# A macaron block with two mixture-of-experts layers: expert results summed in DRAM by accumulating scatters instead of gathered and combined on chip

## The edit

For each layer a DRAM tensor holds the sum of each token. In layer 0 it starts as a copy of the input, in layer 1 chunks of x are written to it after attention. The gates are stored to DRAM too, and for each chunk of slots GpSimd gathers the gates of its rows. ScalarE multiplies the result with them as it copies it from PSUM, in two activations. GpSimd then scatters the two halves with an adding DMA, each of which waits until the one before has landed; the first stands ahead of the slot loads and of the weight split, the second behind them. Empty slots go to 128 spare rows. After layer 0 the sums are loaded as x; at the end they are copied to the output in one DMA from DRAM to DRAM. The combining on VectorE, ScalarE and GpSimd is gone.

```diff
-    results = nc.dram_tensor("expert_results", (K * TOKENS, D), F32, kind="Internal").ap()
+    sums = [nc.dram_tensor(f"token_sums{n}", (TOKENS + P, D), F32, kind="Internal").ap() for n in range(2)]
+    gates_d = [nc.dram_tensor(f"token_gates{n}", (P * K * T, 1), F32, kind="Internal").ap() for n in range(2)]
...
+            def store_gates(layer):
+                sp.wait_ge(gates_ready, layer + 1)
+                sp.dma_start(gates_d[layer].rearrange("(p n) a -> p (n a)", p=P),
+                             half_gate[:].rearrange("p k t -> p (k t)")).then_inc(gates_stored, 16)
 
             for r in range(CH):
                 store_xn(r)
                 if r == 3:
                     sp.wait_ge(keyT_psum, 2 * KT)
                     load_weights(0)
+            store_gates(0)
             experts(0)
             sp.wait_ge(w_split, E * PIECES)
+            for b in range(2):
+                sp.wait_ge(slot_stored[b], 32 * (LAYER_CHUNKS // 2) + 32)
+            for c in range(CH):
+                sp.dma_start(x[:, CT * c:CT * (c + 1), :], sums_v[0][c]).then_inc(x_back[c], 16)
             load_weights(0)
-            for c in range(2):
-                load_results(0, c)
-            for c in range(CH + 3):
-                if c + 2 < CH:
-                    load_results(0, c + 2)
-                if c >= 3:
-                    store_xn(CH + c - 3)
+            for c in range(CH):
+                sp.wait_ge(att_added, c + 1)
+                sp.dma_start(sums_v[1][c], x[:, CT * c:CT * (c + 1), :]).then_inc(sums_stored, 16)
+                store_xn(CH + c)
+            store_gates(1)
             experts(1)
-            for c in range(4):
-                load_results(1, c)
-            for c in range(CH):
-                sp.wait_ge(combined, T + DVE_TILES * (c + 1))
-                sp.wait_ge(pool_combined, c + 1)
-                sp.dma_start(out_v[c], x[:, CT * c:CT * (c + 1), :]).then_inc(out_stored, 16)
-                if c + 4 < CH:
-                    load_results(1, c + 4)
-            sp.wait_ge(out_stored, 16 * CH)
+            for b in range(2):
+                sp.wait_ge(slot_stored[b], 32 * LAYER_CHUNKS + 32)
+            sp.dma_start(out_flat.rearrange("(a r) d -> a (r d)", a=4 * P),
+                         sums[1][0:TOKENS, :].rearrange("(a r) d -> a (r d)", a=4 * P)).then_inc(out_copied, 16)
+            sp.wait_ge(out_copied, 16)
...
                 def load_slots(i, q):
 
-                    pool.wait_ge(cur_ready, i * 4 + copies[0])
+                    pool.wait_ge(cur_ready, i * 6 + copies[0])
                     if not isinstance(i, int) or i or q >= 2:
                         pool.wait_ge(tp_done, i * PAIR + (layer * LAYER_CHUNKS + q - 1))
                     pool.sem_inc(pool_step, 1)
                             out=slot_in[q % 2][:, s, :], out_offset=None, in_=xnorm,
                             in_offset=bass.IndirectOffsetOnAxis(ap=cur_in[:, q // CPE % 2, n:n + 1], axis=0)).then_inc(slot_loaded[q % 2], 16)
 
-                def store_slots(i, q):
-
-                    pool.wait_ge(cur_ready, i * 4 + copies[0])
-                    pool.wait_ge(result_copied, i * PAIR + (layer * LAYER_CHUNKS + q + 2 + 1))
+                def load_gates(i, q):
+
+                    pool.wait_ge(cur_ready, i * 6 + copies[0])
                     pool.sem_inc(pool_step, 1)
                     for s in range(SL):
                         n = q % CPE * SL + s
                         nc.gpsimd.indirect_dma_start(
-                            out=results, out_offset=bass.IndirectOffsetOnAxis(ap=cur_out[:, q // CPE, n:n + 1], axis=0),
-                            in_=slot_out[q % 2][:, s, :], in_offset=None,
-                            bounds_check=K * TOKENS - 1, oob_is_err=False).then_inc(slot_stored[q % 2], 16)
+                            out=slot_gate[:, q % 2, s:s + 1], out_offset=None, in_=gates_d[layer],
+                            in_offset=bass.IndirectOffsetOnAxis(ap=cur_gate[:, q // CPE % 2, n:n + 1], axis=0)).then_inc(gate_loaded[q % 2], 16)
+
+                def store_slots(i, q, sl):
+
+                    if sl == 0:
+                        pool.wait_ge(cur_ready, i * 6 + copies[0])
+                        pool.wait_ge(result_copied, i * PAIR + (layer * LAYER_CHUNKS + q + 2 + 1))
+                        pool.wait_ge(slot_stored[(q + 1) % 2], i * (32 * PAIR // 2) + 32 * (layer * LAYER_CHUNKS // 2 + (q - 1) // 2 + 2))
+                    else:
+                        pool.wait_ge(slot_stored[q % 2], i * (32 * PAIR // 2) + 32 * (layer * LAYER_CHUNKS // 2 + q // 2 + 1) + 16)
+                    pool.sem_inc(pool_step, 1)
+                    n = q % CPE * SL + sl
+                    nc.gpsimd.indirect_dma_start(
+                        out=sums[layer], out_offset=bass.IndirectOffsetOnAxis(ap=cur_out[:, q // CPE, n:n + 1], axis=0),
+                        in_=slot_out[q % 2][:, sl, :], in_offset=None, compute_op=ALU.add).then_inc(slot_stored[q % 2], 16)
 
                 def pair(i, last):
                     for q in range(PAIR):
                             copy_rows(cur_out, rows_out, b, i * 2 + b)
                         if j == CPE - 4 and not (last and b == 1):
                             copy_rows(cur_in, rows_in, 1 - b, i * 2 + (b + 1))
+                        if j == CPE - 3 and not (last and b == 1):
+                            copy_rows(cur_gate, rows_gate, 1 - b, i * 2 + (b + 1))
+                        store_slots(i, q, 0)
                         if not (last and q + 4 >= PAIR):
                             load_slots(i, q + 4)
                         if j < PIECES and not (last and b == 1):
 
                             split(1 - b, i * 2 + (layer * E + b + 1), j)
-                        store_slots(i, q)
-
-                pool.wait_ge(rows_ready, 2 * layer + 1)
+                        store_slots(i, q, 1)
+                        if not (last and q + 2 >= PAIR):
+                            load_gates(i, q + 2)
...
                 copy_rows(cur_in, rows_in, 0, 0)
                 for q in range(4):
                     load_slots(0, q)
-                pool.wait_ge(rows_ready, 2 * (layer + 1))
+                pool.wait_ge(rows_ready, 3 * (layer + 1))
+                copy_rows(cur_gate, rows_gate, 0, 0)
+                pool.wait_ge(gates_stored, 16 * (layer + 1))
+                for q in range(2):
+                    load_gates(0, q)
+                if layer == 1:
+                    pool.wait_ge(sums_stored, 16 * CH)
...
             pool.wait_ge(zeros_ready, 1)
-            part = K * TOKENS // 4
-            for n in range(4):
-                pool.dma_start(results[n * part:(n + 1) * part, :].rearrange("(p a r) d -> p a (r d)", p=P, r=CT),
-                               zeros.unsqueeze(1).broadcast_to([P, part // (P * CT), CT * D])).then_inc(slot_stored[n % 2], 16)
+            part = TOKENS // 2
+            for n in range(2):
+                pool.dma_start(sums[0][n * part:(n + 1) * part, :].rearrange("(a r) d -> a (r d)", a=2 * P),
+                               x_flat[n * part:(n + 1) * part, :].rearrange("(a r) d -> a (r d)", a=2 * P)).then_inc(slot_stored[n], 16)
+                pool.dma_start(sums[n][TOKENS:TOKENS + P, :], zeros[:, 0:D]).then_inc(slot_stored[n], 16)
...
-            for c in range(CH):
-                t = CT * c + DVE_TILES
-                pool.wait_ge(scaled, c + 1)
-                link(nc.gpsimd.tensor_tensor(x[:, t, :], x[:, t, :], results_at(1, c, 0)[:, DVE_TILES, :], ALU.add))
-                nc.gpsimd.tensor_tensor(x[:, t, :], x[:, t, :], results_at(1, c, 1)[:, DVE_TILES, :], ALU.add).then_inc(pool_combined, 1)
...
                         act_e.wait_ge(slot_stored[q % 2], i * (32 * PAIR // 2) + 32 * (layer * LAYER_CHUNKS // 2 + q // 2 + 1))
-                        nc.scalar.copy(slot_out[q % 2], bank[4 + q % 2][:].rearrange("p (s d) -> p s d", s=SL)).then_inc(result_copied, 1)
+                        act_e.wait_ge(gate_loaded[q % 2], i * (32 * PAIR // 2) + 32 * (layer * LAYER_CHUNKS // 2 + q // 2 + 1))
+                        for sl in range(SL):
+                            ins = nc.scalar.activation(slot_out[q % 2][:, sl, :], bank[4 + q % 2][:, sl * D:(sl + 1) * D],
+                                                       ACT.Identity, scale=slot_gate[:, q % 2, sl:sl + 1])
+                        ins.then_inc(result_copied, 1)
...
-            for c in range(CH):
-                act_e.wait_ge(results_loaded[results_place(1, c)], results_count(1, c))
-                for k in range(K):
-                    u = results_at(1, c, k)[:, DVE_TILES, :]
-                    t = CT * c + DVE_TILES
-                    ins = nc.scalar.activation(u, u, ACT.Identity, scale=half_gate[:, k, t:t + 1])
-                ins.then_inc(scaled, 1)
...
-                link(nc.vector.tensor_scalar(row_f[:, 0, :], code, float(P), OUTSIDE, ALU.is_lt, ALU.mult))
```

(82 more changed lines are left out.)

## The computation

```python
x = x + 0.5 * moe(layernorm(x))
x = x + attention(layernorm(x), keys, values)   # gelu scores, divided by their norm
x = x + 0.5 * moe(layernorm(x))

def moe(x):                      # S = 4096, K = 2, E = 8, F = 512, C = 1280
    probs = softmax(x @ Wg); top_vals, top_idx = top_k(probs, K)
    loc = rank of the token within its expert;  keep = loc < C
    gates = top_vals * keep;  gates = gates / max(gates.sum(-1), 1e-9)
    a, g = split(slots_of_expert @ W_in);  out_e = (gelu(a) * g) @ W_out
    return (out_e[top_idx, loc] * gates).sum(over the two choices)
```

## Baseline

| | us |
|---|---|
| median of three runs | 1207.21 |
| lowest, highest | 1204.74, 1207.67 |
| span of the profiled execution | 1206.0 |
| TensorE busy | 1030.5 (85%) |
| VectorE busy | 842.2 (70%) |
| GpSimd busy | 618.2 (51%) |
| ScalarE busy | 466.1 (39%) |
| TensorE busy in 100 to 540 (experts of layer 0) | 391.5 |
| TensorE busy in 600 to 740 (attention) | 138.5 |
| TensorE busy in 800 to 1170 (experts of layer 1) | 362.8 |

### One profiled run, no edit

One profiled execution on the slowest core, in us unless ns is written; L12 is line 12 of the kernel. 1 busy time (PEld: TensorE's weight loads), 2 busy tenths in 40 slices (PEclk: granted clock), 3 DMA queues, 4 the chain that ended last, 5 costly groups with the idle time before them and its releaser, 6 DMA issues.

```text
span 1206.0 us, 21864 instructions
## 1 busy us (share of the span) xinstructions
PE 1030.5 (85%) x7922; PEld 995.6 (83%) x7922; DVE 842.2 (70%) x2108; ACT 466.1 (39%) x940; POOL 618.2 (51%) x607
## 2 busy tenths in 40 slices
PE   4655999999899999369999998369999999999950
PEld 3644999999899999358998897269999999999950
DVE  4887767578477775358788855758768768768538
ACT  4432333233233332056777775233333333333212
POOL 3444556466366563125455543446566556556323
PEclk9955999999899999779999999569999999999985
DMA  9722133132231311421120100212331232322129
GB/s 344 283 69 72 49 103 114 39 99 60 87 109 49 105 58 36 138 68 36 62 73 24 36 19 18 71 40 59 105 104 49 94 109 57 108 81 60 41 74 344
DMA packets 66502, 107.00 MB, mean 89 GB/s; under 512 B 8330, under 2 KB 51340, under 8 KB 66416
## 3 DMA queue, kind: packets, MB, share of 16 engines
q1 hardware_dynamic: 48944, 60.83, 15.2%
q0 software_dynamic: 17472, 45.00, 12.5%
HBM read 69.21 MB, written 41.94 MB: 92 GB/s over the span
## 4 chain that ended last, share of the span: by engine, by line
PE 72%; DVE 8%; issue 4%; DMA 2%; POOL 2%; ACT 2%; SPq 0%; DVEq 0%; POOLq 0%; ACTq 0%
PE bank L544 39%; PE bank L557 19%; PE bank L627 5%; PE bank L638 4%; PE bank L526 3%; DVE x L1035 3%; DVE w_hl L1108 1%; DMA io<-expert_results 1%; POOL oh_code L340 1%; PE bank L489 1%; DMA xn<-expert_results 1%; DVE w_hl L1083 1%; POOL w_hl L348 1%; DVE stats L870 1%; ACT xn L701 1%
## 5 line engine op out<-in xcount | busy, mean ns | idle before, releaser
L544 PE MATMUL bank<-xT,w_hl 128*128 128x256 f32 x3840 | 527.2, 288 | 12.0 <-issue 9.0
L544 PEld LDWEIGHTS bank<-xT,w_hl 128*128 128x128 f32 x3840 | 490.5, 195 | 13.1 <-issue 9.4
L746 ACT ACTIVATE act<-bank 128x256 f32<-128x256 f32 x320 | 122.9, 384 | 501.2 <-PE bank L544 501.2
L557 PE MATMUL bank<-w_hl,m_ring 128*128 128x256 f32 x1920 | 283.5, 284 | 1.8 <-issue 1.2
L368 POOL DMA_INDIRECT io<-normed_tokens,cur_in x160 | 157.0, 981 | 245.1 <-PE bank L526 192.4
L1011 DVE TENSOR_TENSOR act<-act,bank 128x256 f32<-128x256 f32 x320 | 133.4, 417 | 201.4 <-ACT act L746 201.4
L1015 DVE TENSOR_TENSOR m_ring<-act,m_ring 128x256 fp32r<-128x256 f32 x320 | 255.4, 798 | 10.9
L557 PEld LDWEIGHTS bank<-w_hl,m_ring 128*128 128x128 f32 x1920 | 254.2, 193 | 2.7 <-issue 1.8
L379 POOL DMA_INDIRECT expert_results<-io,cur_out x160 | 164.2, 1026 | 92.3 <-issue 92.3
L450 POOL TENSOR_TENSOR sqsum<-sqsum,sq 128x512 f32<-128x512 f32 x56 | 77.1, 1377 | 90.3 <-ACT sq L829 90.2
L348 POOL TENSOR_TENSOR w_hl<-w_raw,w_hl 128x768 fp32r<-128x768 f32 x64 | 119.2, 1865 | 0.6
(11 more groups left out here) (125 smaller groups left out, 890.8 us busy)
## 6 DMA issues: line engine op xcount, KB each, us to landing
w_raw<-in_L_ffn_W_in SPq DMA_DIRECT2D x16, 1024.0 KB, 5.2
io<-expert_results SPq DMA_DIRECT2D x24, 512.0 KB, 5.3
expert_results<-sqsum POOLq DMA_DIRECT2D x4, 2048.0 KB, 17.5
normed_tokens<-xn SPq DMA_DIRECT2D x16, 512.0 KB, 3.5
w_raw<-in_L_ffn_W_out SPq DMA_DIRECT2D x16, 512.0 KB, 7.0
x<-in_L_attn_inputs SPq DMA_DIRECT2D x8, 512.0 KB, 7.6
xn<-expert_results SPq DMA_DIRECT2D x8, 512.0 KB, 8.2
out_x<-x SPq DMA_DIRECT2D x8, 512.0 KB, 7.5
```

Of the source, the lines that this page charges most:

```text
L544: mm = nc.tensor.matmul(bank[s % 4][:, half * SW:(half + 1) * SW], w_in_hl[:, (q // CPE) % 2, a, kt, f0:f0 + P], xT[:, q % 2, c, kt, 0:SW] ...
L557: mm = nc.tensor.matmul(bank[4 + q % 2][:, sl * D:(sl + 1) * D], m_ring[:, s % 4, a, sl * P:(sl + 1) * P], w_out_hl[:, q // CPE, c, ft, :] ...
L746: nc.scalar.activation(m_act[:, s % 4, :], bank[s % 4][:, 0:SW], ACT.Gelu).then_inc(gelu_done, 1)
```

## On the chip

Change in run time: +14.5%.

| | before | after |
|---|---|---|
| median us | 1205.97 (4 runs, 1202.46 to 1207.67) | 1381.72 (4 runs, 1380.32 to 1383.37) |
| span of the profiled execution | 1206.0 | 1378.2 |
| mean granted clock of TensorE | 0.918 | 0.876 |
| GpSimd busy | 618.2 | 859.4 |

The ratio is 1.1455, with a 95% interval of 1.1428 to 1.1482: 14.6% slower. 1246 us was forecast, with 1290 us as the upper end. The indirect gathers and scatters are instructions of GpSimd and are part of its busy time.

What follows compares the result with a forecast made beforehand. TensorE was taken to bound both expert stages, with GpSimd sharing its period. 1207 + 67 for boundaries - 13 for the tail - 8 before attention = 1253, shaded to 1246 us, range 1208 to 1290.

Steps and rivals of the forecast that it cites:

- GpSimd ends the fourth weight split too late at 14 boundaries: Boundaries between experts: GpSimd's last weight split comes after TensorE needs it; about 4.8 us each, 67 us over 14.
- the first scatter, set ahead of slot loads and split, makes the split 3.0 us later than TensorE needs it: Expert boundary: loads start 4.3 us later because the scatter waits for the result copy; 1.3 us spare, TensorE waits 3.0 us.
- GpSimd's chunk takes 9.4 us and that GpSimd is 1.8 us behind at the fourth split: Expert chunks: gathers add 2.6 us to 6.65 us; about 9.4 us against TensorE's 9.07; three index copies of 0.25 us included in the lag.
- the landing of the first scatter hides behind loads and split: Within a chunk: about 4.5 us of loads and split cover the first scatter's landing, 2.6 us as a plain write.
- The clock was not in the sum: Whole kernel: the forecast sum, 1207 + 67 - 13 - 8 = 1253 us, had no term for TensorE's clock.
- 4.8 us: Expert boundaries: forecast cost of one boundary, 67 us over 14.
- the tail gives back about 13 us: After the last scatter: 39 us tail replaced by serial scatters, about 5 us later, and a DRAM copy of 12.5 or 25 us.
- the join of layer 0 and attention, and attention bound by TensorE, give 8 us together: Between layer 0 and attention: the 3.4 us combine and queued weights go, against a serial scatter; about 8 us saved.
- the time freed on VectorE brings nothing in attention: Attention: TensorE bounds it, so VectorE time freed there was claimed to give no gain.

## Afterwards

### Why the prediction was wrong

The main cause: GpSimd, which was busy half of the time, became what TensorE waits for in both expert stages. A chunk of 256 slots took GpSimd 10.9 to 11.8 us of nearly unbroken work where TensorE needs 9.07 us; it ended the last of the four splits of the next expert's weights 11.7 us too late in the mean at 14 boundaries between experts, 163.8 us in all. The same matmuls of the experts ran 23.6 us longer, as the granted clock behind each of these waits was 0.50 or 0.51, the 1.2 GHz level. With plain scatters in place of adding ones and without the gate gathers, and nothing else changed, the kernel took 1243.55 us and not 1381.72 us: 138 of the 176 us lay in what these two put into GpSimd's queue. With both scatters behind the slot loads and the split as before, as well, it took 1211.93 us; the kernel before takes 1205.97 us.

Point by point:

- That it would be slower, because GpSimd ends the fourth weight split too late at 14 boundaries: right. TensorE's wait list of the changed kernel names this one new wait, 14 times.
- That the first scatter, set ahead of slot loads and split, makes the split 3.0 us later than TensorE needs it: right in size. With this order alone changed in the kernel before, TensorE waited 39.9 us at 14 boundaries, 2.85 us each. But this was taken as the larger part of a boundary, and it was the smaller: that kernel took 1271.16 us, and the changed kernel with the order put back 1357.55 us.
- That GpSimd's chunk takes 9.4 us and that GpSimd is 1.8 us behind at the fourth split: this is the step that failed. The three chunks up to that split took 11.8, 11.8 and 10.9 us, and GpSimd was 7.3 us behind. Three terms were too small. An adding scatter was charged as the plain one, 1.0 us; it held GpSimd for 1.62 us, which is 3.7 us over the six scatters of three chunks, and with plain scatters alone the kernel took 1285.4 us. An index copy was charged 0.25 us; it took 0.21 us, and the next instruction waited some 0.9 us for it, so a chunk with one was 0.9 us longer, 1.8 us in all. The rest of a chunk was a little too short: with plain scatters and no index copy in it a chunk took 9.6 us and not 9.4 us. The two gathers, charged 2.6 us, were right. Each of these is small, but the lag is the difference of two nearly equal numbers, GpSimd's chunk and TensorE's, and it adds up: without the copies 0.3 us a chunk was forecast and 1.8 us came.
- That the landing of the first scatter hides behind loads and split: right for that pair, though the landing was 3.9 us and not the 2.6 us of a plain write. The forecast said nothing of the landing of the second, for which the first scatter of the next chunk waits. From start to start two adding scatters need 4.4 to 4.7 us, so where the gate gathers are gone the wait for the landing takes their place: with the gathers alone left out the chunks took 10.9 to 11.1 us and the kernel 1350.29 us. With nothing else in the queue two such scatters in each chunk would take 8.8 to 9.4 us, about the 9.07 us of TensorE.
- The clock was not in the sum. The same matmuls of the experts ran 23.6 us longer here, and 13.9 us longer with the order alone changed in the kernel before. The failed lag and this are most of the miss: 14 waits of 11.7 us and not 4.8 us are 97 us.
- That the tail gives back about 13 us: right in size, 11.6 us, and partly by luck, as two misses cancel. Three scatters and not two ran one after the other behind the last result copy, 4.4 to 4.7 us apart, where 5 us were charged for a series of two. The copy from DRAM to DRAM of 4.2 MB landed in 15.3 us, near the lower of the two bounds, 12.5 and 25 us.
- That the join of layer 0 and attention, and attention bound by TensorE, give 8 us together: the place was wrong, the size near. The join itself cost 2.0 us, as the last scatters ran in series there too, and the attention stretch was 6.9 us shorter; together 4.9 us. That the time freed on VectorE brings nothing in attention was also said. In the first 25 us of that stretch of the kernel before, TensorE waited 2.67 us for ScalarE's normalized tokens and 1.13 us for VectorE, while VectorE combined results; in the changed kernel the same waits came to 0.26 us.

The timeline of the changed kernel ahead of the join shows that series, with nothing else in GpSimd's queue:

```profile
582.08 0.84 ACT L772 ACTIVATE io<-bank,slot_gate 128x256 f32<-128x256 f32 x2 [2.33 <-PE bank L565]
584.81 1.57 POOL L382 DMA_INDIRECT token_sums<-io,cur_out  x1 [3.00 <-DMA token_sums<-io,cur_out]
589.42 1.56 POOL L382 DMA_INDIRECT token_sums<-io,cur_out  x1 [3.04 <-DMA token_sums<-io,cur_out]
593.91 1.55 POOL L382 DMA_INDIRECT token_sums<-io,cur_out  x1 [2.94 <-DMA token_sums<-io,cur_out]
```

The waits between the scatters can't simply be dropped. The Trainium skill, "DMA: Bandwidth & Descriptors", section "Rules for kernel authors", says that an accumulating DMA reads its destination and writes it later, that another write landing in between is lost, and that one must wait for the earlier DMA's semaphore. No run here shows a lost sum. But two scatters hold the same token only where they belong to different experts, since a token's two experts differ; within an expert they share nothing but spare rows, which are never read. So the waits may be needed only where the expert changes. That was not tried. In the changed kernel GpSimd waited only 36.2 us for scatters in all, so it would bring little there by itself; with the gate gathers left out it waited 184.8 us.

What stays open: how much of the 6.9 us in attention came from the work taken off VectorE was not separated, nor was the cost of the index copies by a run of its own. The kernels without the gate gathers or with plain scatters were run once each.

### What to carry to other kernels

Where one engine's in-order queue holds work with a deadline for the engine that bounds the kernel, add up that queue for one period, with the gaps between instructions and the round trips of its own waits, and compare it with the period before moving anything onto it; a mean busy share of 51% hid that in a chunk of 9.07 us with a weight split GpSimd waited for only 2.0 to 2.4 us. Beyond that room the loss is not the added time once, but what accumulates until the next deadline, plus the clock that TensorE can lose in a wait. And DMAs that must wait for each other have a rate of their own, one in 4.4 to 4.7 us here for adding scatters and one in 3.3 us for plain ones, which a saving elsewhere in the queue doesn't lift.

### What the hardware showed beyond what was expected

- An indirect scatter of 128 rows of 1 KB that adds held GpSimd for 1.62 us, a plain one for 1.02 us, and landed in 3.9 us against 2.5 us (means of 160 for the first two, medians of 160 for the landings).
- An indirect gather of 128 single numbers of 4 bytes held GpSimd for 0.99 us, as long as one of 128 rows of 1 KB (1.00 us): the bytes of a row made no difference. The number of rows was not varied.
- Waits of TensorE of 2.8 to 2.9 us were enough for its clock to fall at some boundaries and not at others: behind the 14 waits in the kernel before with the new order alone, the granted clock was 1.00 at 5 and 0.50 at 4. Behind waits of 10.9 to 12.9 us it was 0.50 or 0.51 at all 14.
- A scatter of 128 KB issued together with a load of 1.5 MB had its follower start 8.0 us after it, where 4.7 to 4.9 us is usual in that kernel. The Trainium skill, "DMA: Bandwidth & Descriptors", section "Anatomy of one DMA — SWDGE (gpsimd) path", gives 2.0 us and the bytes at 436 GB/s for a DMA of GpSimd, an estimated 2.3 us for 128 KB; the plain scatters come near it with 2.5 us, the adding ones with 3.9 us and those beside a large load are above it.
